# A DLRM tower: the first macro's lookups, spreading of ids and transposes in a new order

### What is the reference?

```python
# 2048 samples, 27 features, tables of 1000, 1250, 12500 and 125000 rows of 128 floats
e = jnp.stack([tbl_f[ids[:, f]] for f in range(27)], axis=1)     # (2048, 27, 128)
dot = jnp.einsum('bnd,bmd->bnm', e, e)
z = dot.reshape(2048, 27 * 27)[:, pairs]                         # the 351 pairs i < j
h = jnp.concatenate([z, dense_ctx], axis=1)                      # (2048, 367)
h = jnp.maximum(h @ W_top1 + b_top1, 0.0)                        # 512
h = jnp.maximum(h @ W_top2 + b_top2, 0.0)                        # 256
y = h @ W_top3                                                   # (2048, 1)
```

### Which lines change?

The ids of the first macro are spread by matmuls on `f32r` operands, from a copy of a corner of `ident` and from ids that are kept in the place of the last `table_hi`, which is therefore rounded after the last spreading. The first group's lookup takes its two tables one after the other (`look_up_first`). VectorE makes each rest of a later group ahead of a part of that group's one-hot rows. The turns of tile 0 stand one by one between the lookups of groups 1 to 5. In the other macros the lookup of group 5 stands ahead of the even tile's turns on TensorE, and ScalarE copies that tile's turned rows after the shift of the next macro's group 1 and after the copy of group 5's lookup.

```diff
@@ -94,7 +94,6 @@
     assert all(tables[f].shape[0] == ROWS_P * c for f, c in zip(one_hot, CHUNKS)) and N2 == 2
 
 
-    EARLY = 4
     looks = [(m, g) for m in range(MACROS) for g in range(NGR) if g < NGR - 1 or m not in GATHER_ALL]
     look_no = {x: i for i, x in enumerate(looks)}
     first_unit, units = {}, 0
@@ -113,12 +112,15 @@
         rows_due.append(counts[i % RING])
 
 
-    bank_uses = [("look", 0, g) for g in range(EARLY)]
+    bank_uses = [("look", 0, 0), ("look", 0, 1)]
+    for g in range(TG):
+        bank_uses += [("turn", 0, g)] + [("look", 0, g + 2)]
     for m in range(MACROS):
-        bank_uses += [("look", m, 4)] * (m > 0)
+        bank_uses += [("look", m, g) for g in (4, 5) if m > 0 and (m, g) in look_no]
         for h in range(2):
-            bank_uses += [("turn", 2 * m + h, g) for g in range(len(row_groups(2 * m + h)))]
-            after = [(m, 4)] * (m == 0) + [(m, 5), (m + 1, 0), (m + 1, 1)] if h == 0 else [(m + 1, 2), (m + 1, 3)]
+            if m > 0 or h > 0:
+                bank_uses += [("turn", 2 * m + h, g) for g in range(len(row_groups(2 * m + h)))]
+            after = [(m + 1, 0), (m + 1, 1)] if h == 0 else [(m + 1, 2), (m + 1, 3)]
             bank_uses += [("look", *x) for x in after if x in look_no]
     use_of = {u: i for i, u in enumerate(bank_uses)}
 
@@ -131,6 +133,7 @@
             return ctx.enter_context(nc.semaphore(name))
 
         ident = sb("ident", [P, P])
+        group_of_row = sb("group_of_row", [NGR, NGR], f32r)
         shifts = {w: sb(f"shifts{w}", [P, 2]) for w in WIDTHS}
         table_hi = [sb(f"table_hi{k}", [P, CHUNKS[k], DIM], f32r) for k in range(NO)]
         table_lo = [sb(f"table_lo{k}", [P, CHUNKS[k], DIM], f32r) for k in range(NO)]
@@ -163,7 +166,7 @@
 
 
         first_ids = feats_t[0:NGR, 0:2, :].bitcast(i32).rearrange("p c b -> p (c b)")
-        first_ids_f = feats[:, :, :].rearrange("p h i -> p (h i)")[0:NGR, 0:2 * MACRO]
+        first_ids_f = table_hi[NO - 1][:, :, :].rearrange("p c d -> p (c d)")[0:NGR, 0:2 * MACRO]
 
         look = [ctx.enter_context(nc.psum_tensor(f"look{i}", [P, BANK], f32)) for i in range(BANKS)]
         prod = ctx.enter_context(nc.psum_tensor("prod", [P, 2, BANK], f32))
@@ -330,7 +333,7 @@
 
                 if g >= 2:
                     pe.wait_ge(ids_shifted, g - 1)
-                nc.tensor.matmul(prod[:, g % 2, :], ident[0:NGR, g:g + 1].broadcast_to([NGR, P]), first_ids_f,
+                nc.tensor.matmul(prod[:, g % 2, :], group_of_row[:, g:g + 1].broadcast_to([NGR, P]), first_ids_f,
                                  start=True, stop=True).then_inc(ids_spread, 1)
 
             def turn_rows(t, first=0, last=None):
@@ -366,6 +369,26 @@
                     last.then_inc(hot_used, 1)
                     if quads and quads[u + 1] > quads[u]:
                         products(t, quads[u], quads[u + 1])
+
+            def look_up_first():
+
+                k, n = GROUPS[0]
+                bank = open_bank(("look", 0, 0))
+                for i in range(n):
+                    pe.wait_ge(lo_made, k + i + 1)
+                    for u in range(UNITS[0]):
+                        pe.wait_ge(hot_made, u + 1)
+                        for part in range(2):
+                            c = part * UNITS[0] + u
+                            at = (part * n + i) * MACRO
+                            seen = hot[u % HOTS][0:ROWS_P, at:at + MACRO]
+                            half = bank[:, i * MACRO:(i + 1) * MACRO]
+                            nc.tensor.matmul(half, table_hi[k + i][0:ROWS_P, c, :], seen,
+                                             start=(c == 0 and i == 0), stop=False, skip_group_check=True)
+                            last = nc.tensor.matmul(half, table_lo[k + i][0:ROWS_P, c, :], seen,
+                                                    start=False, stop=(c == CHUNKS[k] - 1), skip_group_check=True)
+                        if i == n - 1:
+                            last.then_inc(hot_used, 1)
 
             def products(t, lo, hi):
                 if lo == 0:
@@ -492,11 +515,10 @@
                     layer3(m - 2)
                 if m > 0:
                     look_up(m, 4)
-                turn_rows(2 * m)
-                if m == 0:
-                    look_up(m, 4)
                 if (m, 5) in look_no:
                     look_up(m, 5)
+                if m > 0:
+                    turn_rows(2 * m)
                 if 1 < m < LAST:
                     layer3(m - 2)
                 if m < LAST:
@@ -514,12 +536,19 @@
                     look_up(m + 1, 2, 2 * m + 1, FIRST_QUADS)
                     look_up(m + 1, 3, 2 * m + 1, THEN_QUADS)
 
-            pe.wait_ge(first_ids_cast, 1)
+            pe.wait_ge(first_ids_cast, 2)
             spread_ids(0)
             spread_ids(1)
-            for g in range(EARLY):
-                look_up(0, g)
-                spread_ids(g + 2)
+            look_up_first()
+            spread_ids(2)
+            spread_ids(3)
+            look_up(0, 1)
+            for g in range(TG):
+                if g + 4 < NGR:
+                    spread_ids(g + 4)
+                turn_rows(0, g, g + 1)
+                if g + 2 < NGR - 1:
+                    look_up(0, g + 2)
             for m in range(MACROS):
                 macro(m)
             turn_tail(0)
@@ -545,6 +574,8 @@
 
             def round_table(k):
                 act.wait_ge(table_in[k], 32)
+                if k == NO - 1:
+                    act.wait_ge(ids_spread, NGR)
                 nc.scalar.copy(table_hi[k][0:ROWS_P, :, :], coming[k]).then_inc(hi_made, 1)
 
             def copy_turned(t, first=0, last=None):
@@ -624,19 +655,18 @@
 
             def macro(m):
                 if m == 0:
-                    copy_turned(0, 0, 3)
-                    round_table(NO - 1)
-                    copy_turned(0, 3)
                     shift_ids(1, 0)
                     copy_looked_up(0, 4)
+                    copy_turned(0, 3)
                 else:
                     pack_both(m - 1)
                     shift_ids(m + 1, 0)
                     copy_looked_up(m, 4)
-                    copy_turned(2 * m)
                 shift_ids(m + 1, 1)
                 if (m, 5) in look_no:
                     copy_looked_up(m, 5)
+                if m > 0:
+                    copy_turned(2 * m)
                 if m < LAST:
                     shift_ids(m + 1, 2)
                     shift_ids(m + 1, 3)
@@ -665,21 +695,25 @@
             round_table(1)
             shift_ids(0, 1)
             round_table(2)
+            shift_ids(0, 2)
             round_table(3)
-            shift_ids(0, 2)
+            copy_looked_up(0, 0)
             round_table(4)
             round_table(5)
-            copy_looked_up(0, 0)
             shift_ids(0, 3)
+            copy_looked_up(0, 1)
+            copy_turned(0, 0, 1)
             round_table(6)
             round_table(7)
-            copy_looked_up(0, 1)
             shift_ids(0, 4)
             round_table(8)
             copy_looked_up(0, 2)
+            copy_turned(0, 1, 2)
             round_table(9)
+            round_table(10)
             shift_ids(0, 5)
             copy_looked_up(0, 3)
+            copy_turned(0, 2, 3)
             for m in range(MACROS):
                 macro(m)
             copy_turned(TILES - 1, TG - 1)
@@ -696,6 +730,7 @@
             dve.wait_ge(first_ids_in, 16)
             nc.vector.tensor_copy(first_ids_f, first_ids).then_inc(first_ids_cast, 1)
             dve.wait_ge(consts_made, N_CONSTS)
+            nc.vector.tensor_copy(group_of_row[:, :], ident[0:NGR, 0:NGR]).then_inc(first_ids_cast, 1)
 
             def make_rest(k):
                 dve.wait_ge(hi_made, k + 1)
@@ -791,11 +826,16 @@
                 make_hot(m + 1, 4, 0, 3)
                 turn_blocks(2 * m + 1)
 
-            for g in range(NGR - 1):
-                make_hot(0, g, 0, 2)
+            make_hot(0, 0, 0, 2)
+            make_rest(0)
+            make_hot(0, 0, 2, 3)
+            make_rest(1)
+            make_hot(0, 0, 3)
+            for g in range(1, NGR - 1):
                 make_rest(2 * g)
+                make_hot(0, g, 0, 1)
                 make_rest(2 * g + 1)
-                make_hot(0, g, 2)
+                make_hot(0, g, 1)
             for m in range(MACROS):
                 macro(m)
             copy_feats_t(LAST - 1)
```

### What did one profiled run look like?

How to read it: one execution, slowest core, us unless ns; L and a number is a source line. 1 busy time by engine, 2 the same in 40 slices (tenths; PEclk the granted TensorE clock), 3 DMA queues, 4 the chain that set the end, 5 groups by cost and what they waited for, 6 DMA issues and landing times.

```text
span 360.9 us, 13652 instructions
## 1 busy us (share of the span) xinstructions
PE 348.7 (97%) x6180; PEld 312.8 (87%) x6180; DVE 241.5 (67%) x271; ACT 163.3 (45%) x345; POOL 256.3 (71%) x272
## 2 busy tenths in 40 slices
PE   4899999999999999999999999999999999998987
PEld 1778988999999999999899889999999899996876
DVE  4797997889087944989277962889548890971321
ACT  5478636463427444462535535282342734351402
POOL 6788777777777777777777777777777777777300
PEclk9999999999999999999999999999999999999999
DMA  7995448344232423344232522424332442222100
GB/s 208 257 264 133 109 104 224 82 113 118 53 84 82 119 70 81 85 113 112 58 84 57 143 70 53 114 82 119 84 81 55 121 95 53 55 58 56 34 4 1
DMA packets 17545, 35.08 MB, mean 97 GB/s; under 512 B 5778, under 2 KB 7067, under 8 KB 17488
## 3 DMA queue, kind: packets, MB, share of 16 engines
q0 software_dynamic: 8384, 17.19, 19.7%
q1 hardware_dynamic: 8560, 16.76, 17.5%
q10 hardware_dynamic: 544, 0.27, 0.3%
HBM read 34.19 MB, written 0.01 MB: 95 GB/s over the span
## 4 chain that ended last, share of the span: by engine, by line
PE 92%; DVE 5%; ACT 1%; issue 1%; DVEq 0%
PE look L362 25%; PE look L364 22%; PE prod L384 14%; PE mlp L397 11%; PE look L342 7%; PE mlp L403 7%; DVE table_lo L702 3%; PE look L463 2%; PE mlp L392 2%; DVE hot L715 1%; PE prod L333 1%; PE mlp L442 1%; ACT shifted L574 1%; PE look L403 1%; ACT emb L583 0%
## 5 line engine op out<-in xcount | busy, mean ns | idle before, releaser
L313 POOL DMA_INDIRECT rows<-in_tbl,index x262 | 255.3, 974 | 80.9 <-issue 78.3
L715 DVE TENSOR_SCALAR hot<-shifted 125x1056 fp32r<-125x1056 f32 (+3 forms) x185 | 195.6, 1104 | 79.1 <-PE look L364 70.5
L362 PE MATMUL look<-hot,table_hi 125*128 125x256 f32 x690 | 176.9, 295 | 4.0 <-DVE table_lo L702 3.4
L364 PE MATMUL look<-hot,table_lo 125*128 125x256 f32 x690 | 168.4, 282 | 0.0
L362 PEld LDWEIGHTS look<-hot,table_hi 125*128 125x128 f32 x690 | 131.0, 190 | 13.5 <-DVE table_lo L702 7.8
L364 PEld LDWEIGHTS look<-hot,table_lo 125*128 125x128 f32 x690 | 131.3, 190 | 0.2
L574 ACT ACTIVATE shifted<-id_rows,shifts 125x512 f32<-125x512 int32 (+1 forms) x78 | 50.8, 705 | 43.7 <-DVE hot L715 42.4
L583 ACT COPY emb<-look 128x256 f32<-128x256 f32 (+1 forms) x90 | 33.7, 463 | 70.3 <-PE look L364 47.9
L384 PEld LDWEIGHTS prod<-emb 128*26 128x26 f32 x4096 | 44.3, 103 | 13.6 <-issue 2.6
L384 PE MATMUL prod<-emb 128*26 128x26 f32 x4096 | 54.2, 191 | 1.2 <-issue 0.7
L397 PE MATMUL mlp<-feats_t,w_sb 128*128 128x256 f32 x168 | 39.0, 385 | 0.9 <-DVE feats_t L723 0.9
(11 more groups left out here) (52 smaller groups left out, 96.8 us busy)
## 6 DMA issues: line engine op xcount, KB each, us to landing
id_rows<-in_ids_t SPq DMA_DIRECT2D x35, 256.0 KB
rows<-in_tbl,index POOLq DMA_INDIRECT x262
emb<-in_tbl SPq DMA_DIRECT2D x5, 448.0 KB
byj<-in_tbl SPq DMA_DIRECT2D x2, 448.0 KB
w_sb<-in_tbl SPq DMA_DIRECT2D x2, 448.0 KB
emb<-in_tbl SPq DMA_DIRECT2D x1, 560.0 KB
id_rows<-in_ids_t SPq DMA_DIRECT2D x4, 128.0 KB
w_sb<-in_w SPq DMA_DIRECT2D x2, 256.0 KB
```

What stands on the lines that cost most here:

```text
L313: nc.gpsimd.indirect_dma_start(out=rows[r][:, i * DIM:(i + 1) * DIM], out_offset=None, in_=tables[order[first + i]], in_offset=bass.Indire ...
L362: nc.tensor.matmul(half, table_hi[k + i][0:ROWS_P, c, :], seen, start=(c == 0 and i == 0), stop=False, skip_group_check=True)
L364: last = nc.tensor.matmul(half, table_lo[k + i][0:ROWS_P, c, :], seen, start=False, stop=(c == CHUNKS[k] - 1), skip_group_check=True)
L715: nc.vector.tensor_scalar(hot[x % HOTS][0:ROWS_P, 0:pieces * PIECE].rearrange("p (a b) -> p a b", b=PIECE), shifted[use % 2][0:ROWS_P, 0:p ...
```

### How long did it take before?

| what | value |
|---|---|
| time, median of 3 runs | 362.57 us (362.22 to 362.74) |
| profiled execution: time, span | 362.72 us, 360.9 us |
| TensorE busy | 348.7 us (97%) |
| VectorE, ScalarE, GpSimd busy | 241.5, 163.3, 256.3 us |
| share of TensorE, VectorE, ScalarE in the chain that ended last | 92%, 5%, 1% |
| granted TensorE clock, mean | 1.0 |
| rounding one table of 1000 rows (ScalarE, L548) | 1.05 us |
| rest of one table of 1000 rows (VectorE, L702) | 1.22 us |
| spreading the ids of one group (TensorE, L333, two matmuls) | 1.06 us on the chain |

### Faster or slower?

Run time went up by 0.67%.

The changed kernel is slower: the ratio of its times to those of the kernel before is 1.0067, 95% interval 1.0042 to 1.0092, so 2.4 us (1.5 to 3.3). Medians of ten executions each: 365.77 us against 362.85 us. The profiled execution took 364.31 us, with a span of 362.3 us.

What follows compares the result with a forecast made beforehand. TensorE, busy through nearly the whole span, was taken to set the time. Terms: 2.2 us gained, about 3.6 lost, 0.2 lost at the gathers, 0.4 gained in odd macros: about 1.2 us slower, 363.7 us, from 361.5 to 365.0.

Steps and rivals of the forecast that it cites:

- The stalls in macros 2, 4 and 6: Macros gathering all tables: shift before copies of turned rows delays the next lookup about 1.2 us each, about 3.6 us lost.
- The gain of the first macro: First macro: lookups start near 8 us, not 10.1; last rest near 36.4 us, not 38.2; 2.2 us gained in the sum.
- The wait for table 3: First macro: group 2's shift precedes table 3's rounding on ScalarE; both end near 16.4 us, table 3's rest near 17.6 us.
- the second lookup would end about where it did: First macro, TensorE: despite the earlier start, the second lookup ends about when it did in the kernel before.
- The forecast's own terms: First macro after the second lookup: VectorE is the limit, about 5.1 us a group, against 5.2 us.
- The loss at the gathers: Tile 5: gathers land under 1 us before its transposes; little more than 1 us of front gain survives; 0.2 us lost.
- The strongest way to the other side: First macro: VectorE not held by table 3, front gains 5 us, rows come in time, giving 361.2 us.
- The odd macros: Odd macros: nothing beyond 0.2 us expected in each; 0.4 us gained in the sum.

### Why the direction was right and the size was not

The forecast was 363.7 us, 1.1 us slower; it came out 2.4 us slower (1.5 to 3.3), with a median of 365.77 us, above the range that ended at 365.0 us. The main cause is a new order on ScalarE: in macros 2, 4 and 6 the shift of ids stands ahead of the copies that free TensorE's banks. With the copies alone put ahead again, the changed kernel took 361.98 us, 3.2 us less, and was 0.2% faster than the kernel before.

- **The stalls in macros 2, 4 and 6, forecast at 3.6 us: right in place and nearly in size, with the wait misread.** The prediction read from the timeline that the next lookup started as soon as the second copy had freed its bank, and added the 1.2 us of a shift three times. The lookup was not held by that copy: before and after it follows two matmuls of the third layer by 0.52 us. What waits is the fifth turn, which uses the bank of the first: about 0.9 us for the first copy in each of the three macros. The lookup behind it came 1.14 us later in macro 2, and the stretches to the next tile's turns grew by 1.33, 0.79 and 1.04 us. The new later order alone, on the old first macro, cost 4.0 us (3.0 to 4.9), so the stall needs nothing else.
- **The gain of the first macro, forecast at 2.2 us: this term was mis-sized.** With the later macros put back, the new first macro was 0.8 us faster (0.1 to 1.5), its loss at the gathers included. The wait for table 3 was foreseen, and so was the time of its rest, 17.6 us, which ended at 18.1 us. The step that failed is the next one: that the second lookup would end about where it did. It ended at 23.75 us instead of 21.01 us. The prediction put nothing on the clock: TensorE had been idle for 3.3 us, its granted clock fell to the 1.2 GHz level, and the lookup took 5.6 us. ScalarE's copies of that lookup then held up the rounding of table 6, VectorE idled 1.57 us, and the last rest of the first macro ended at 37.5 us, not at the 36.4 us forecast (38.2 us before). In an execution of the kernel with the later macros put back, with more of the lower clock (mean 0.991), it ended at 39.0 us. With the idle stretch filled by matmuls of no use, the clock stayed at 2.4 GHz, the lookup took 4.1 us, and the kernel about 1.3 us less, which is what the forecast was short by. The last rest then ended at 36.3 us, the forecast's 36.4 us, in part by luck: table 3's rest ended 0.8 us later than forecast, while VectorE took 4.8 to 4.9 us a group and not 5.1 us. The forecast's own terms, four one-hot rows of 0.7 us and two rests of 1.2 us, add up to 5.2 us. The Trainium skill, in "TensorE: Matmul & The Clock Gate", Part 1, says that "the default state is throttled, and activity releases the throttle"; the trace agrees, with a granted clock of 0.73 from 20 to 25 us, behind the idle stretch of the changed kernel.
- **The loss at the gathers, forecast at 0.2 us at tile 5: wrong place.** The wait came at tile 1, 0.7 us. Its last gather went out at 50.12 us, when the loads of the weights followed at 51.03 us, and its rows took 5.4 us. The weights stand in their queue behind the last load of ids for macro 1, which waits for a shift on ScalarE, so the sooner the first macro is done, the earlier they come. With table 3 rounded ahead of the shift of group 2's ids, the first macro reached tile 1's turns 4.3 us earlier, but the gather went out only 3.1 us earlier, and the weights started at 46.71 us, just ahead of it. Its rows took 6.8 us to land, TensorE waited 3.3 us, the clock fell there, and the kernel took 366.9 us. The strongest way to the other side in the forecast, 361.2 us, asked for a first macro not held by table 3 and for rows that come in time. This kernel met the first condition and failed the second, so that way stays untried. That the weights make the rows late was not tried by itself either; the full DMA engines (0.95 and 1.03) and the times of issue speak for it. The Trainium skill, in "DMA: Bandwidth & Descriptors", Queues, rings and completion order, says that an engine takes turns between the queues it has work for; a gather that shares the engines with bulk loads and lands 6.8 us after its issue agrees with that.
- **The odd macros, forecast at 0.4 us gained: not seen.** Two kernels that differ in their order alone had ratios of 0.9977 and 0.9978, each with an interval of 0.7 us to either side, so 0.4 us is not excluded.

The measured terms add up: 0.8 us gained in the first macro and 3.2 us lost by the shift make 2.4 us. They do so almost by construction, since putting back the copies alone and putting back all orders of the later macros gave the same time. The run that stands apart, the later order alone on the old first macro, gave a loss of 4.0 us (3.0 to 4.9). Against the forecast the first macro gave 1.2 us less than its 2.0 us with the gathers taken off. The 0.4 us by which the stalls were cheaper and the 0.4 us that the odd macros did not show cancel, which is luck.

### What carries over to other kernels?

Where an engine works in order, ask of each piece moved ahead who waits for what now stands behind it: 1.3 us of shifts ahead of copies cost TensorE about 1 us three times over, and one rounding behind a wait for ids idled two engines for 3.3 us. Price an idle stretch of TensorE with its clock as well, by the rows at the lower level. And before counting an earlier finish, look for the transfers that it releases, and for the gathers that they will meet.

### What did the runs show of the hardware?

The granted clock fell after idle stretches of 3.3 us, in two different places, and a lookup of 32 matmuls then took 5.6 us instead of 4.1 us. With only the later macros changed, three waits of 0.9 us left it at a mean of 1.0. How long the low clock lasted differed between executions of one kernel: means of 0.995 and 0.991, with medians 1.2 to 1.3 us apart in the three kernels that had several of each. The mean does not show the start: in both kernels more than half of the first lookup's matmuls came 0.21 us apart, as at the lower level, and 0.12 us apart only from 13.7 us on before and 12.3 us after, while the granted clock of those windows reads 1.00.

In the first macro gathers took up to 1.84 us to issue, against 0.94 us elsewhere. They do so beside one-hot rows of 1024 elements, which VectorE makes in 0.69 us; beside the later macros' rows of 1056 elements, 1.2 us each, gathers keep to 0.94 us, but for four of 1.15 to 1.18 us. The Trainium skill, in "SBUF — State Buffer", SBUF: two separate sides, says that VectorE's faster modes with two ports and GpSimd hold a shared pair of ports by turns, each for a whole instruction; these lengths would fit, but no run here changed the rows' length alone.
